# Two-layer graph network and LSTM: gathers with fp16 counts and rows in two scaled fp16 parts, h W2 of layer two in its own banks

## The edit

Counts and rows become fp16. The sum of squares of all scaled rows of a layer is found (Square with an accumulated sum on ScalarE, a matmul with ones across partitions, a reduction on VectorE), and from its exponent a power of two `up` and its inverse `down`, by integer operations on the bits. The whole rows are kept in float32; ScalarE writes the first part (row times `up`), VectorE the second (what is left of it). GpSimd does no part any more. `down` is taken out in the bias step of layer one and in the norms of layer two. In layer two h W2 goes to banks `own2`, two tiles ahead of the gather, and VectorE adds it in an instruction of its own. The limit of the counts' branch rises from 255 to 2047.

```diff
-            def first_part(stage, t, n):
+            def square_rows(stage, layer, t):
+                n = layer * T + t
                 wait_filled(act, stage, t)
-                nc.scalar.activation(row_part[0][:, t, :], bank(stage, t)[0:R, :], ACT.Copy,
-                                     scale=norm_c[0:R, t:t + 1]).then_inc(part1_ready, 1)
-            def second_part(stage, t):
-                wait_emptied(act, stage, t)
-                nc.scalar.copy(row_part[1][:, t, :], left[t % 2]).then_inc(part2_ready, 1)
...
+                nc.scalar.activation(squared_row[t % 2], bank(stage, t)[0:R, :], ACT.Square, scale=norm_c[0:R, t:t + 1],
+                                     accum_out=row_sq[0:R, layer, t:t + 1]).then_inc(row_squared, 1)
+            def first_parts(stage, layer):
+                act.wait_ge(scale_known, layer + 1)
                 for t in range(T):
...
+                    wait_emptied(act, stage, t)
+                    if t >= T // 2:
+                        act.wait_ge(part2_ready, layer * T + t - T // 2 + 1)
+                    nc.scalar.activation(row_parts[:, t, 0, :], whole_row[:, t, :], ACT.Copy,
+                                         scale=up[0:R, layer:layer + 1]).then_inc(part1_ready, 1)
...
-            def left_out(stage, n_before):
+            def whole_rows(stage, layer):
                 for t in range(T):
...
+                    dve.wait_ge(row_squared, layer * T + t + 1)
+                    empty(nc.vector.tensor_scalar(whole_row[:, t, :], bank(stage, t)[0:R, :], norm_c[0:R, t:t + 1], None,
+                                                  ALU.mult), stage, t)
+            def power_of_two(layer):
+                at = slice(layer, layer + 1)
+                wait_filled(dve, "size", layer)
+                empty(nc.vector.tensor_reduce(rows_sq[:, at], bank("size", layer)[:, 0:T], AX.X, ALU.add), "size", layer)
+                wait_emptied(dve, "size", layer)
+                nc.vector.tensor_scalar(half_exp[:, at], rows_sq[:, at].bitcast(I32), 24, None, ALU.arith_shift_right)\
+                    .then_inc(scale_step, 1)
+                dve.wait_ge(scale_step, 2 * layer + 1)
+                nc.vector.tensor_scalar(up[:, at].bitcast(I32), half_exp[:, at], -(1 << 23), 204 << 23, ALU.mult, ALU.add)\
+                    .then_inc(scale_known, 1)
+                nc.vector.tensor_scalar(down[:, at].bitcast(I32), half_exp[:, at], 1 << 23, 50 << 23, ALU.mult, ALU.add)\
+                    .then_inc(scale_step, 1)
+            def second_parts(layer, span):
+                for t in span:
+                    dve.wait_ge(part1_ready, layer * T + t + 1)
+                    nc.vector.scalar_tensor_tensor(out=row_parts[:, t, 1, :], in0=whole_row[:, t, :],
+                                                   scalar=up[0:R, layer:layer + 1], in1=row_parts[:, t, 0, :],
+                                                   op0=ALU.mult, op1=ALU.subtract).then_inc(part2_ready, 1)
...
-            left_out("y1", 0)
+            whole_rows("y1", 0)
+            power_of_two(0)
+            second_parts(0, range(T // 2))
             for n, (a, w) in enumerate(DEGS):
                 wait_filled(dve, "deg", n)
                 empty(nc.vector.tensor_scalar(root_b[:, a:a + w], bank("deg", n)[:, 0:w], 1.0, None, ALU.max), "deg", n)
+            second_parts(0, range(T // 2, T))
             dve.wait_ge(root_ready, len(DEGS))
...
             for k in range(K):
-                nc.vector.tensor_tensor(h0T[:, k, :], h0T[:, k, :], root_b, ALU.mult).then_inc(h0_scaled, 1)
+                nc.vector.scalar_tensor_tensor(out=h0T[:, k, :], in0=h0T[:, k, :], scalar=up[:, 0:1], in1=root_b,
+                                               op0=ALU.mult, op1=ALU.mult).then_inc(h0_scaled, 1)
             diagonal(w21, ALPHA * (1.0 - BETA[0]), scaled21, folded21)
...
             with pe.Else():
                 for f in range(K):
-                    gather_columns(3, f, 1)
+                    gather_columns(2, f, 1)
...
                 through("y2", t, colA, w12)
+            row_sizes(1)
+            for t in range(AHEAD):
+                own_rows(t)
...
                 for t in range(T):
-                    gather_rows(3, t, 1)
+                    gather_rows(2, t, 1)
+                    if t + AHEAD < T:
+                        own_rows(t + AHEAD)
                     if t > 0:
                         turn_late(t - 1)
...
             for t in range(T):
                 u = temp[t % 2][0:R, :]
+                wait_filled(dve, "own2", t)
+                empty(nc.vector.scalar_tensor_tensor(out=u, in0=bank("own2", t)[0:R, :], scalar=norm_own[0:R, t:t + 1],
+                                                     in1=b2_rows, op0=ALU.mult, op1=ALU.add), "own2", t)
+                wait_emptied(dve, "own2", t)
                 wait_filled(dve, "agg2", t)
-                empty(nc.vector.scalar_tensor_tensor(out=u, in0=bank("agg2", t)[0:R, :], scalar=norm_c[0:R, t:t + 1],
-                                                     in1=b2_rows, op0=ALU.mult, op1=ALU.add), "agg2", t)
+                empty(nc.vector.scalar_tensor_tensor(out=u, in0=bank("agg2", t)[0:R, :], scalar=norm_sum[0:R, t:t + 1],
+                                                     in1=u, op0=ALU.mult, op1=ALU.add), "agg2", t)
```

More of the change, by code:

```diff
@@ L81, in gnn_lstm_kernel @@
         END = TEMP_AT + 3 * BANK
-        assert LEFT_AT + 2 * D <= FRONT_AT and XT_AT + K * N <= W_AT and END >= W_AT + 3 * HALF
+        assert LEFT_AT + 2 + 2 * D <= FRONT_AT and XT_AT + K * N <= W_AT and END >= W_AT + 3 * HALF
         arena = sb("arena", [P, END])
@@ L96, in gnn_lstm_kernel @@
         counts = region(A_AT + T * N // 2, T * N // 2, R).bitcast(I16).rearrange("p (t n) -> p t n", t=T)
-        adj = [region(A_AT + n * T * N // 2, T * N // 2, R).bitcast(BF16).rearrange("p (t n) -> p t n", t=T)
+        adj = [region(A_AT + n * T * N // 2, T * N // 2, R).bitcast(F16).rearrange("p (t n) -> p t n", t=T)
                for n in range(2)]
[L99 to L103, removed]
+        adj_flat = region(A_AT, T * N + 2, R).bitcast(F16)
+        row_parts = region(ROWS_AT, T * D, R).bitcast(F16).rearrange("p (t m d) -> p t m d", t=T, m=2)
+        whole_row = region(PART_END - T * D, T * D, R).rearrange("p (t d) -> p t d", t=T)
+        past_adj = region(LEFT_AT, 2, R)
+        squared_row = [region(LEFT_AT + 2 + n * D, D, R) for n in range(2)]
         colA = region(COLS_AT, K * N).rearrange("p (k n) -> p k n", k=K)
@@ L214, in gnn_lstm_kernel @@
         norm_c = sb("norm_c", [P, T])
+        norm_sum = sb("norm_sum", [P, T])
+        norm_own = sb("norm_own", [P, T])
+        row_sq = sb("row_sq", [P, 2, T])
+        rows_sq = sb("rows_sq", [P, 2])
+        half_exp = sb("half_exp", [P, 2], I32)
+        up = sb("up", [P, 2])
+        down = sb("down", [P, 2])
         bias_r = sb("bias_r", [3 * K + G, P])
@@ L244, in gnn_lstm_kernel @@
         many_ready = sem("many_ready")
+        row_squared = sem("row_squared")
+        scale_step = sem("scale_step")
+        scale_known = sem("scale_known")
         part1_ready = sem("part1_ready")
         part2_ready = sem("part2_ready")
-        part3_ready = sem("part3_ready")
         filled = [sem(f"filled{b}") for b in range(BANKS)]
@@ L356, in gnn_lstm_kernel @@
         TAIL = ([("y1", 4), ("most", 0), ("norm", 0)] + [("y1", t) for t in range(5, T)]
-                + all_of("deg", len(DEGS)))
+                + all_of("deg", len(DEGS)) + [("size", 0)])
         held = [place["y1", t][0] for t in range(EARLY)]
@@ L361, in gnn_lstm_kernel @@
         for product in TAIL:
[L362 to L365, removed]
+            put(product, next(later) if product[0] in ("y1", "size") or product[1] > 0 else spare)
+        AHEAD = 2
+        LAST_STAGES = all_of("own2", AHEAD)
+        for t in range(T):
+            LAST_STAGES += [("agg2", t)] + [("own2", t + AHEAD)] * (t + AHEAD < T) + [("x2T", t - 1)] * (t > 0)
+        Z_FROM = len(LAST_STAGES)
         LAST_STAGES += all_of("z", X_LATE) + [("x2T", T - 1)] + all_of("z", G * B)[X_LATE:]
         later = itertools.cycle(range(BANKS))
-        for product in all_of("agg1", K * B) + all_of("y2", T):
+        for product in all_of("agg1", K * B) + all_of("y2", T) + [("size", 1)]:
             put(product, next(later))
-        later = itertools.cycle((4, 5, 6, 7, 0, 1, 2, 3))
-        assert (len(LAST_STAGES) + 4) % BANKS == 0
+        later = itertools.cycle([(n - len(LAST_STAGES)) % BANKS for n in range(BANKS)])
         for product in LAST_STAGES + all_of("out", T) + all_of("again", T):
@@ L507, in _ @@
             wait_first(sp, "y2", T)
-            sp.wait_ge(part3_ready, 2 * T)
+            sp.wait_ge(part2_ready, 2 * T)
             for j in range(K):
@@ L591, in _ @@
                 begin = end
[L593 to L596, removed]
             def unit(n, s, sw, i, k):
@@ L653, in through, with row_sizes @@
                 fill(mm, stage, t)
```

(103 more changed lines are left out.)

## What the kernel has to compute

```python
def _gcn2_layer(h, h0, src, dst, norm, w1, w2, b, layer):
    beta = log(1.0 / layer + 1.0)
    x = h * norm
    agg = segment_sum(x[src], dst, num_segments=N)
    agg = agg * norm
    f, f0 = agg * 0.9, h0 * 0.1
    rst = (1 - beta) * f + beta * (f @ w1) + (1 - beta) * f0 + beta * (f0 @ w2) + b
    return relu(rst)

h = layernorm(x) @ fc_w.T + fc_b
norm = clip(deg, 1.0, None) ** -0.5
out = _gcn2_layer(_gcn2_layer(h, h, ..., layer=1), h, ..., layer=2)
x = x + out
x = x + lstm(layernorm(x))
```

## The kernel as it stood

| | |
|---|---|
| time, median of 3 runs | 919.13 us (918.55 to 923.01) |
| the profiled execution's own time | 919.6 us |
| its span, first to last instruction | 917.7 us |
| mean granted TensorE clock | 0.991 |
| TensorE (PE) busy | 870.9 us, 95% |
| VectorE (DVE) busy | 559.1 us, 61% |
| ScalarE (ACT) busy | 484.7 us, 53% |
| GpSimd (POOL) busy | 296.3 us, 32% |
| column gathers of layer one with h W2 | 168.5 to 266.3 us |
| y of layer two | 266.6 to 301.2 us |
| row gathers of layer two with h W2 | 301.2 to 404.2 us |

### Profiler output for the unedited kernel

The page is one execution under the profiler, slowest core; times in us unless marked ns, Lnnn a source line. Parts: engine busy times, 40 slices in busy tenths (PEclk is TensorE's granted clock), DMA queues, the critical chain, the costliest instruction groups (busy, mean ns, idle before and its releaser), DMA issues.

```text
span 917.7 us, 14169 instructions
## 1 busy us (share of the span) xinstructions
PE 870.9 (95%) x4502; PEld 504.7 (55%) x4502; DVE 559.1 (61%) x1030; ACT 484.7 (53%) x974; POOL 296.3 (32%) x462
## 2 busy tenths in 40 slices
PE   3799899999999999999999999999999999999993
PEld 1344534455544444445455466666666777566672
DVE  5976874740011233232333269999999566999986
ACT  7633534200013100004655469999999454888793
POOL 3422303100003100000221136666666333566662
PEclk9999999999999999999999999999999999999997
DMA  9000001000000601001111049000000000000003
GB/s 287 16 1 1 0 1 58 2 1 1 1 0 1 195 25 32 23 23 34 46 46 47 11 196 360 5 1 1 1 2 1 1 2 1 1 2 1 1 1 113
DMA packets 18737, 35.42 MB, mean 39 GB/s; under 512 B 1427, under 2 KB 9807, under 8 KB 18290
## 3 DMA queue, kind: packets, MB, share of 16 engines
q1 hardware_dynamic: 18671, 34.55, 11.5%
HBM read 19.18 MB, written 15.36 MB: 38 GB/s over the span
## 4 chain that ended last, share of the span: by engine, by line
PE 86%; DVE 6%; ACT 3%; issue 2%; POOL 1%; DMA 0%; SPq 0%; DVEq 0%; POOLq 0%
PE ps L864 33%; PE ps L832 15%; PE ps L651 8%; PE ps L784 7%; PE ps L765 7%; PE ps L666 4%; PE ps L789 4%; PE ps L702 4%; PE ps L772 4%; DVE arena L1349 2%; DVE arena L1199 1%; DVE arena L1198 1%; ACT arena L936 1%; ACT arena L1068 1%; ACT arena L929 1%
## 5 line engine op out<-in xcount | busy, mean ns | idle before, releaser
L864 PE MATMUL ps<-arena 128*128 128x313 f16 (+1 forms) x2560 | 350.5, 296 | 2.6 <-ACT ps L1088 1.8
L864 PEld LDWEIGHTS ps<-arena 128*128 128x128 f16 x2560 | 240.0, 97 | 113.1 <-ACT ps L1088 19.7
L604 POOL TENSOR_TENSOR arena<-arena 128x313 f32<-128x313 f32 (+1 forms) x160 | 121.2, 758 | 349.4 <-ACT arena L1070 255.0
L1068 ACT ACTIVATE arena<-arena 128x939 f32<-128x939 f32 (+1 forms) x160 | 157.6, 985 | 69.7 <-DVE arena L1349 52.9
L1349 DVE SCALAR_TENSOR_TENSOR arena<-ps,arena 128x936 f32<-128x936 f32 (+3 forms) x144 | 169.4, 1176 | 30.7 <-PE ps L864 30.6
L1363 DVE TENSOR_TENSOR_SCAN arena<-arena 128x313 f32<-128x313 f32 (+1 forms) x160 | 166.7, 1042 | 7.2 <-POOL arena L604 7.1
L832 PE MATMUL ps<-arena 128*128 128x512 f32 (+1 forms) x384 | 134.6, 512 | 0.0
L832 PEld LDWEIGHTS ps<-arena 128*128 128x128 f32 x384 | 72.3, 189 | 61.3 <-issue 61.1
L1198 DVE TENSOR_SCALAR arena<-arena 125x500 bf16<-125x500 int16 x208 | 71.8, 345 | 26.5 <-PE ps L702 24.2
L1092 ACT ACTIVATE arena<-arena 128x313 f32<-128x313 f32 (+1 forms) x160 | 73.6, 460 | 9.6 <-DVE arena L1363 4.4
L624 POOL TENSOR_TENSOR arena<-arena 128x313 f16<-128x313 f32 (+1 forms) x96 | 71.0, 740 | 8.9 <-DVE arena L1312 8.7
(11 more groups left out here) (164 smaller groups left out, 808.6 us busy)
## 6 DMA issues: line engine op xcount, KB each, us to landing
zx_kept<-arena SPq DMA_DIRECT2D x1, 10000.0 KB, 27.0
arena<-in_L_gnn_w SPq DMA_DIRECT2D x4, 1024.0 KB, 12.1
arena<-in_x SPq DMA_DIRECT2D x5, 448.0 KB
x_kept<-arena SPq DMA_DIRECT2D x10, 224.0 KB
arena<-x_kept SPq DMA_DIRECT2D x1, 2240.0 KB
out<-arena SPq DMA_DIRECT2D x10, 224.0 KB
arena<-in_L_ffn_W_f SPq DMA_DIRECT2D x8, 256.0 KB, 2.9
arena<-in_L_ffn_W_i SPq DMA_DIRECT2D x8, 256.0 KB, 3.1
```

The source lines that it names most:

```text
L604: nc.gpsimd.tensor_tensor(g[:, 1, :], g[:, 1, :], g[:, 3, :], ALU.mult).then_inc(ig_ready, 1)
L864: mm = nc.tensor.matmul(ps[:, 4 * (n % 2) + q, 0:w], w_part[part][:, k, q, j * P:(j + 1) * P], oper[sw.source][:, k, a:a + w], start=(part ...
L1068: nc.scalar.activation(g[:, 0:3, :], z[:, 0:3, :], ACT.Sigmoid).then_inc(unit_gated, 1)
```

## On the chip

Change in run time: -3.7%.

The kernel after takes 886.09 us (median of 4 runs, 884.96 to 887.54), beside 919.66 us for the kernel before on the same chip: a ratio of 0.963, 95% interval 0.9601 to 0.9659, or 33.6 us less. The forecast was 885 us, 880 to 892.

What follows compares the result with a forecast made beforehand. The prediction took TensorE to bound both layers: 919.1 - 43.1 (gathers) + 1 (layer one's start) + 1.4 (layer two's wait) + 5 (stall) + 1.5 (clock) = 884.9 us. It expected 885 us, 880 to 892.

Steps and rivals of the forecast that it cites:

- The gathers: Column gathers of layer one and row gathers of layer two: a third of their matmuls goes, together 43.1 us less.
- Layer two: Before the row gathers TensorE waits about 1.4 us; two h W2 products laid ahead (2 x 3.44 us) cover scale and parts.
- Layer one: First gather starts 1 us later; VectorE scales h late, so TensorE stalls about 5 us, once, after the shorter gather.
- VectorE's row of work up to the diagonal: Layer one: ten second parts of 0.75 us and three degree copies from near 169.5, then scaling and diagonal, ending near 186.
- the terms of 1, 5 and 1.5 us: Costs added to the time: layer one's later start 1 us, TensorE's stall there 5 us, lower granted clock 1.5 us.
- The clock: After idle stretches TensorE's granted clock falls, as before to 0.57 over 3.4 us; 1.5 us were added.
- The feared case: The stall leaves TensorE at the lower clock for layer one's rest: some 65 us double, near 950 us; slower: 0.01.
- Layer norms stay hidden: Layer two, between row gathers: LayerNorm takes VectorE under 5 us of a tile's 8.2, so it adds no time.

## Looking back

### Why the prediction came out right, and where one step was wrong

The kernel became 33.6 us faster, 886.09 us for 919.66 us (885 us were forecast), because the gathers have a third fewer matmuls and TensorE alone bounds them. That is shown: the kernel before, with only its third part left out of the gathers, took 875.37 us, and the stretch of its gathers shrank by 42.8 us. The new chain (squares, sum, power of two, then the parts) takes 8.4 us of that back. The gain came out by the forecast's mechanism; that the total came out so close is in part luck.

- **The gathers: 43.1 us less were forecast.** Right. A column gather went from 15.97 to 10.65 us and a row gather from 6.48 to 4.32 us, together 42.9 us; 20 fp16 matmuls took as long as 20 bf16 ones, 4.32 us.
- **Layer two: 1.4 us more for the last square and the sum, the rest covered by two h W2 products laid ahead.** Right: 1.3 us passed between the end of y (286.65 us) and these products (287.96 us), and the gather followed them without a gap. With the products put behind the gathers the kernel took 893.49 us; that is 7.4 us more. In the trace of that layer 2.9 us of it went when the branch on the counts ahead of the gathers was taken out as well: TensorE had idled 5.2 us there in place of 1.6, and its next gather had run at the lower clock. The prediction had not seen that second cost, which the two products laid ahead also cover.
- **Layer one: the gather begins 1 us later, and a stall of 5 us comes behind it, ahead of the h W2 products, since VectorE scales h too late.** This is the step that failed. The gather began 5.5 us later after y than before, and nothing stood ahead of the h W2 products. The third of the matmuls that sum the degrees writes into PSUM bank 0, which the first gather fills; VectorE, which takes its work in order, empties that bank behind five second parts. The prediction followed the order of VectorE's work to the scaling of h, but not to the bank's release on the way, though in the kernel before the first gather already waited 0.96 us for that same eviction. With that product in another bank, the idle time ahead of the gather fell from 6.33 to 2.45 us and a stall of 1.33 us appeared where the prediction had put it; the h W2 products began only 2.3 us sooner.
- **Why the sum held all the same: errors that cancelled.** VectorE's row of work up to the diagonal ends 18.3 us after y, whether TensorE waits ahead of the gather or behind it: so it was in the kernel after and with the degree product in another bank. It had been forecast some 2 us longer, with an end near 186 us. It ended at 183.58 us, since the second parts began at 168.84 us for 169.5 and five of them took 3.40 us, 0.68 us each for the 0.75 assumed. But the bank and the lower clock kept TensorE until 185.99 us, which is where the forecast had put the end of the stall. So the terms of 1, 5 and 1.5 us, forecast as 7.5 us, were met by 5.5 us of later start and 1.55 us of lower clock, 7.05 us.
- **The clock: 1.5 us were added for a fall after the stall.** Right in size, but at another place and after another wait: the first gather took 12.20 in place of 10.65 us, at 0.50 of full speed over its first 2.7 us, after 6.3 us of idling. The feared case, the lower clock for the rest of layer one, did not come: the clock was at 0.97 over the next 2.5 us, and the next gather took 10.65 us.
- **Layer norms stay hidden.** Right: TensorE went from one row gather to the next without a gap, mostly every 8.2 us, and it was VectorE that waited for the gathers, up to 3.9 us each.

### What to carry to other kernels

Here dropping matmuls of a stage that TensorE alone bounds gave their time back (42.8 of 42.9 us), but whatever prepares their operands has then less to hide behind: add up the helper engine's whole row of work up to the last operand that the stage needs, and compare it with the shortened stage. Follow also each PSUM bank that the stage fills to the eviction that frees it, and see what stands ahead of that eviction in its engine's order. Lay independent matmuls ahead where the pipeline has to wait for a global value; here two of them covered both the wait and the branch that follows it.

### What the runs showed of the hardware that was not expected

A branch on TensorE showed a price when it came right behind a wait. With the h W2 products put behind the row gathers, the wait for the last square and the sum's matmul stand directly ahead of the branch; the first row gather then began 5.2 us after the sum's matmul, 3.7 us after its first operand was written, and with the branch taken out 1.63 us after that matmul. The profile's view of the DMA queues counts packets of a kind called instruction; with the branch, two of them (0.03 MB) ran between 290 and 294 us, in that gap:

```profile
DMA packets 2, 0.03 MB, mean 8 GB/s; under 512 B 0, under 2 KB 0, under 8 KB 0
...
q8 instruction: 2, 0.03, 6.3%
```

This agrees with the Trainium skill, Runtime: NRT & Kernel Launch, section "Instruction fetch mechanics", by which a taken branch to code outside the part already loaded waits for a DMA to bring it. That these two packets were TensorE's code is not shown, but two more facts fit it: with the branch taken out no such packet ran between 283 and 294 us, and in the kernel after two ran between 288 and 290 us, while TensorE was busy with the products laid ahead. The 1.1 us between the first part and the gather of layer one, seen with the degree product in another bank, may be the same; that branch was not taken out, so it stays open.

The matmuls of layer one's y, the same in all kernels here, took 17.3 us (granted clock 1.00), 19.0 us (0.91) and 20.1 us (0.86) in the profiled executions of different kernels; why is open. Differences of 1 to 2 us between whole times are therefore better read from the stage that was changed.
